# Two attentions with the heads in their own 32 partitions, norm factors behind the products, and some vector work on ScalarE and GpSimd

## The chip, the cores and the metric

The kernel is one program that runs on all 8 cores of one Trainium2 chip, with no exchange between cores. Each core takes 2 of the 16 batch items. The metric is the device time in microseconds (us) of the slowest core.

The engines are named as the profile names them: PE is TensorE (products and transposes, which write to the accumulator banks, PSUM), DVE is VectorE, ACT is ScalarE, POOL is GpSimd, SP issues transfers. Each engine runs its own list of instructions strictly in the written order and waits at semaphores.

## The reference, cut to what matters

Per batch item x and the context have 128 tokens of 256 channels. Four blocks follow one another, each added to x:

```python
x = x + _L0_xattn_ref(_layernorm(x), ctx, ctx)      # P: 8 heads of 16 rows; the keys are the context itself
x = x + _L0_ffn_ref(_layernorm(x), gate, ...)       # M: 8 experts, the best 2 of a token, and a shared one
x = x + _L1_xattn_ref(_layernorm(x), ctx, ...)      # Q: 16 heads of 16 channels
x = x + _L1_ffn_ref(_layernorm(x), weight, ...)     # F: one product, scaled, with a bias

# P, per head (16 rows of 128): softmax over the 256 channels n
qk = jnp.einsum('bdm,bdn->bmn', qh, kh) * scale
ret = jnp.einsum('bmn,bcn->bcm', jax.nn.softmax(qk, axis=-1), vh)
# M, expert e of a token: its score s multiplies the input
h = jax.nn.silu(xb @ w1e.T) * (xb @ w3e.T); oe = h @ w2e.T        # xb = s * xt
hs = jax.nn.silu(xt @ shared_w1.T) * (xt @ shared_w3.T)
# Q: both sides are normed, then softmax over the 128 context tokens
q = rms_norm(linear(x, q_w, q_b), norm_q_w); k_img = rms_norm(linear(ctx, k_img_w, k_img_b), norm_k_img_w)
```

The text branch of Q has fewer keys than its image branch asks for and gives nothing here. The four layer norms are called P, M, Q and F below, as in the kernel; inside Q the keys and the queries have an RMS norm each.

## The kernel before, in words

Nothing loops over tiles. A core has two items, b = 0 and 1, and every function takes b; the calls are written out by hand, one list for each engine (the end of each engine's block), so that one item's work fills the other's gaps. The bank names are `sc0` to `sc3`, `up0`, `up1`, `gen0`, `gen1`: eight banks of 128 x 512 numbers.

**First attention.** The softmax needs each row's maximum, and the output needs the scores the other way round (n on partitions). So the scores are made twice. `score_pair` makes them with the m on partitions, 4 products of 512 columns for each half j; a product takes 32 partitions (2 heads of 16 rows), whose keys ACT has spread over two copies with zeros (`pair_keys`, `pair_queries`). `max_first` on DVE reduces a bank to 2 negated maxima. `max0_split` writes each maximum as two bf16 parts, `turn_max_first` turns them on PE, ACT copies them (`max0_rows`). `again_scores` makes the scores the other way round, `again_max` adds the maxima by two small bf16 products for each bank, `exp_first` on ACT takes the exponential of a bank. `apply_first` multiplies with the values, whose rows hold a one for the denominator; the result is copied, turned, divided and turned back (`raw_first`, `turn_raw_first`, `divide_first`, `turn_back_first`).

**Experts.** `ln_apply('M')` waits for the norm factor from POOL, `turn_norm` turns the normed item, `gate` (PE) makes 8 columns, `exp_gate` (ACT) and `gate` (DVE, ten small instructions) give the two best scores. `routed_up` makes 4 experts at a time for both weights, `tanh_experts` is ACT, `silu` and `hidden` are DVE (`hidden` is 4 instructions of 128 columns), `turn_hidden`, `keep_hidden` and `expert_down` end it. The shared expert has its hidden channels on partitions: `shared` on PE (4 products), `tanh_shared`, `shared_hidden`.

**Second attention.** Keys are made and scaled on DVE (`k_bias`, `scale_keys`), turned and kept. The query gets bias, its RMS factor and weight (`q_bias`, `q1_weigh`), is turned and spread with zeros over two copies by ACT and DVE (`pair_second_queries`). Again scores, 4 maxima, split, turned, copied, again scores with `again_max_second`, in two halves of 2 banks each; `exp_second`, `apply_second` (denominators, then values), `invert_second`, `divide_second`, `output`.

**PE fillers.** `keep_busy`, `busy_for_scores` and `busy_again` are products of zeros that nobody reads. There are 9 at the start, 4 before the first scores, 4 between 9 and 14 us and one later.

**Transfers.** SP loads `xc` (x and context of an item, 256 KB each) and `consts` first; POOL loads the three expert weights with a conversion to bf16, in the order w2, w1, w3.

## Time and profile before

| | us |
|---|---|
| the three runs shown | 75.15, 75.33, 76.09 |
| their median | 75.33 |
| the profiled execution, its own time | 75.89 |
| its span on the slowest core (core 2) | 74.0 |
| spans of the other cores | 72.0 to 73.4 |
| busy on core 2: PE, DVE, ACT, POOL | 63.1, 52.5, 34.4, 16.8 |
| last instruction of DVE ends | 69.8 |

The span runs from a core's first instruction to its last, the end of the stores included. Busy times overlap, since the engines work side by side; PE's is modelled and so above what it really streamed. A "timeline" is the list of instructions in order of time; a "chain" follows the last instruction back to whatever released it. All rows quoted are of core 2 unless said otherwise.

### The profile page before, as it was taken

Reading aid. Unit: us, or ns where it says so; the run is one execution under the profiler, and the core shown is the slowest. Engines: PE = TensorE matmul, PEld = TensorE weight load, DVE = VectorE, ACT = ScalarE, POOL = GpSimd, SP = SyncE. Lnnn points to the kernel's source line nnn. Section 1 sums busy time; section 2 is a strip of 40 time slices with the busy share of each in tenths; the row PEclk is TensorE's granted clock in tenths of the full one; section 3 lists DMA queues with packets and bytes.
Section 4 is the critical chain, followed back from the end, with each engine's and each line's share of the span. In section 5 each row is a group of like instructions: output and inputs, shape, how many; then the busy total and the mean of one; then the engine's idle time right before and its main releaser. Section 6 shows DMA issues by size and latency. Waiting matters only on the chain.

```text
span 74.0 us, 1667 instructions; the slowest of 8 cores (72.0 to 74.0 us)
## 1 busy us (share of the span) xinstructions
PE 63.1 (85%) x618; PEld 39.9 (54%) x618; DVE 52.5 (71%) x152; ACT 34.4 (46%) x89; POOL 16.8 (23%) x45
## 2 busy tenths in 40 slices
PE   3999789699999999999589796989998999988400
PEld 1353132176446658758456473666677776967300
DVE  4544599999333545899999999498873995887500
ACT  0089360269848957156528629411755049022000
POOL 2030919000000080604000592052200000308200
PEclk9999999999999999999999999999999999999995
DMA  0911970289999679810000000000000000000220
GB/s 12 225 35 65 126 300 13 87 165 174 164 155 177 126 208 306 322 43 4 0 0 0 0 0 0 0 9 0 0 0 0 9 0 0 9 0 4 71 73 2
DMA packets 2457, 5.34 MB, mean 72 GB/s; under 512 B 400, under 2 KB 1168, under 8 KB 2448
## 3 DMA queue, kind: packets, MB, share of 16 engines
q1 hardware_dynamic: 2016, 3.65, 18.7%
q0 software_dynamic: 432, 1.57, 12.9%
q8 instruction: 5, 0.08, 0.4%
q14 instruction: 4, 0.03, 0.2%
HBM read 6.54 MB, written 0.26 MB: 92 GB/s over the span
## 4 chain that ended last, share of the span: by engine, by line
PE 52%; DVE 31%; issue 5%; ACT 5%; DVEq 0%; ACTq 0%
PE sc L887 8%; DVE nmax L616 7%; DVE h_tok L695 6%; PE gen L988 5%; PE sc L1110 4%; DVE silu L686 3%; PE sc L963 2%; PE sc L871 2%; PE sc L927 2%; DVE probs L763 2%; PE gen L866 2%; PE up L1155 2%; PE gen L871 2%; ACT probs L476 1%; PE up L1140 1%
## 5 line engine op out<-in xcount | busy, mean ns | idle before, releaser
L616 DVE TENSOR_REDUCE nmax<-sc 128x2 f32<-128x512 f32 x12 | 7.5, 682 | 0.9 <-PE sc L927 0.9
L887 PE MATMUL sc<-idle 128*128 128x512 bf16 x15 | 6.6, 591 | 1.6 <-DVE idle L573 1.2
L927 PE MATMUL sc<-k_pair,xnP 32*128 32x512 f32 x24 | 5.9, 634 | 0.0
L729 DVE TENSOR_REDUCE nmax<-sc 128x4 f32<-128x512 f32 x6 | 3.9, 685 | 1.2 <-PE sc L1099 1.2
L887 PEld LDWEIGHTS sc<-idle 128*128 128x128 bf16 x15 | 2.0, 138 | 4.3 <-issue 2.5
L871 PE MATMUL sc<-kvw,ctxT 128*128 128x256 f32 x16 | 4.1, 380 | 0.0
L988 PE MATMUL gen<-probs,val 128*32 128x256 f32 x64 | 4.1, 384 | 0.0
L963 PE MATMUL sc<-q_pair,xc 32*128 32x512 f32 x12 | 4.0, 636 | 0.0
L296 POOL TENSOR_SCALAR veM<-mvM 128x1 f32<-128x1 f32 x2 | 0.4, 190 | 15.7 <-DVE mvM L558 15.7
L442 ACT ACTIVATE probs<-sc 128x512 f32<-128x512 f32 x6 | 3.3, 601 | 1.2 <-PE sc L974 1.2
L333 POOL TENSOR_TENSOR probs<-x,rows 128x256 f32<-128x256 f32 x2 | 1.5, 730 | 10.3 <-DVE x L756 10.3
L329 POOL TENSOR_TENSOR x_ob<-x,rows 128x256 f32<-128x256 f32 x2 | 1.4, 725 | 9.8 <-DVE x L701 9.8
L963 PE MATMUL up<-q_pair,xc 32*128 32x512 f32 x12 | 3.6, 611 | 0.0
L471 ACT ACTIVATE th<-up,half_score 128x128 f32<-128x128 f32 x8 | 2.3, 368 | 2.7 <-DVE half_score L671 2.7
L442 ACT ACTIVATE probs<-up 128x512 f32<-128x512 f32 x6 | 3.3, 594 | 0.4 <-PE up L974 0.2
L1110 PE MATMUL sc<-q_pair,kT 32*128 32x256 f32 x24 | 3.4, 400 | 0.0
L476 ACT ACTIVATE probs<-sc 128x512 f32<-128x512 f32 x6 | 3.2, 594 | 0.4 <-PE sc L1123 0.4
L433 ACT COPY nmax_rows<-gen 64x128 bf16<-64x128 bf16 x4 | 1.0, 260 | 4.8 <-PE gen L1116 4.8
L400 ACT ACT_TABLE_LOAD x1 | 1.3, 1283 | 4.0 <-DMA consts<-in_consts 4.0
L871 PE MATMUL gen<-qof,x3nT 128*128 128x256 f32 x8 | 2.3, 405 | 0.9 <-ACT x3nT L412 0.9
L871 PEld LDWEIGHTS sc<-kvw,ctxT 128*128 128x128 f32 x16 | 2.8, 190 | 0.4
L406 ACT ACTIVATE q_pair<-xnP,consts 128x256 f32<-128x256 f32 x4 | 2.0, 501 | 1.8 <-DVE xnP L562 1.8
(200 smaller groups left out, 170.1 us busy)
## 6 DMA issues: line engine op xcount, KB each, us to landing
w<-in_w POOLq DMA_DIRECT2D x3, 512.0 KB, 12.8
rows<-in_rows SPq DMA_DIRECT2D x1, 768.0 KB, 5.7
qof<-in_qof SPq DMA_DIRECT2D x1, 768.0 KB, 8.1
xc<-in_xc SPq DMA_DIRECT2D x2, 256.0 KB, 3.8
kvw<-in_kvw SPq DMA_DIRECT2D x1, 512.0 KB, 4.2
small<-in_small SPq DMA_DIRECT2D x1, 264.0 KB, 4.7
rows<-in_rows SPq DMA_DIRECT2D x1, 256.0 KB, 8.9
out_y<-probs SPq DMA_DIRECT2D x4, 64.0 KB, 1.6
```

What stands on the lines that cost most here:

```text
L442: nc.scalar.activation(probs0[b][:, PAIR * g:PAIR * g + PAIR, i, :], again_banks[b][i][g][:, :].rearrange("n (p m) -> n p m", p=PAIR), ACT ...
L471: nc.scalar.activation(th[b][:, e, :], first_banks[k][:, e % 4 * HID:(e % 4 + 1) * HID], ACT.Tanh, scale=half_score[b][:, e:e + 1]).then_i ...
L476: nc.scalar.activation(probs1[b][:, 4 * r:4 * r + 4, :].rearrange("p h t -> p (h t)"), second_banks[b][r][:, :], ACT.Exp).then_inc(exp1, 1)
L616: V.tensor_reduce(nmax0[b][:, j, PAIR * g:PAIR * g + PAIR], score_banks[b][j][g][:, :].rearrange("m (p n) -> m p n", p=PAIR), AX.X, ALU.ma ...
L695: V.scalar_tensor_tensor(h_tok[b][:, e, :], silu2[b][:, e, :], squared[b][:, e:e + 1], third_banks[k][:, e % 4 * HID:(e % 4 + 1) * HID], A ...
L729: V.tensor_reduce(nmax1[b][:, 4 * r:4 * r + 4], second_banks[b][r][:, :].rearrange("p (h n) -> p h n", h=4), AX.X, ALU.max, negate=True).t ...
L871: last = mm(out, xT[:, c, :], w[:, c, :], start=c == 0, stop=c == C - 1)
L887: mm(out[:, 0:columns], idle[:, 0:128], idle[:, 0:columns], start=True, stop=True)
L927: mm(score_banks[b][j][g][:, :], pair_rows(xn["P"][b], g)[:, j * 128:(j + 1) * 128], pair_rows(k_pair[b], g)[:, :, :].rearrange("r p n -> ...
L963: mm(again_banks[b][i][g][:, :], pair_rows(xc[b], g)[:, 1, i * 128:(i + 1) * 128], pair_rows(q_pair[b], g)[:, :, :].rearrange("r p m -> r ...
L988: last = mm(gen[b][32 * t:32 * t + 32, half * D:(half + 1) * D], val0[b][:, i, 4 * half + t, :], probs0[b][:, 4 * half + t, i, :], start=i ...
L1110: mm(second_banks[b][g][:, c * D:(c + 1) * D], pair_rows(kT[b], g)[:, c, :], pair_rows(q1_pair[b], g)[:, c, :, :].rearrange("r p m -> r (p ...
```

## The change

- **Layout.** Each head gets 32 partitions of its own: 16 rows, a 17th row, 15 unused. x comes padded from memory (`xp`), the context as `kp` of 17 rows, whose 17th row is ones; the padding of `k_pad` is zeroed on DVE ahead of its transfers, of which there are 4 for each item, 2 by SP and 2 by ACT. x is loaded once more as `x_res` for the residual.
- **Maximum as a row.** `max_first` writes the maxima into a zeroed tile, whose transpose holds them in the 17th row; `add_maxima` on DVE adds it to the queries. With the ones in the keys' 17th row the product then subtracts the maximum by itself. `max0_split`, `max0_rows`, `again_max`, `pair_keys` and `pair_queries` go. The second attention does the same, with `k_spread` and `q_spread`: the maxima are written straight into `q_spread`, which is turned a second time.
- **Norm factors.** M, the second norm: only the mean is taken off before the products (`center`), the factor stands in the scales of ACT and in the scores. The factors of Q and F were applied behind their products before and still are. New in Q is that the query's RMS factor is multiplied in after the first scores (`scale_queries`).
- **Shared expert.** Tokens on partitions; its two products are in the gate's, now of 264 columns; one transpose (`turn_shared`) and one copy (`keep_shared`) are added.
- **Moved off DVE.** `hidden` of the second four experts: ACT scales the third product (`keep_third`), POOL multiplies (`hidden_late`). `scale_keys` goes to ACT, `center_weights` to POOL after a copy by ACT (`keep_means`).
- **Fillers.** 7 at the start, no other.
- **Order.** All lists are written anew; w1, w3, w2 is the new order of the weights, qof goes ahead of the second half of rows, `y` is stored in 2 transfers and no longer 4.

```diff
-            def max0_split(b):
-            def again_max(b, i, g):
-                for p in range(PAIR):
-                    last = mm(again_banks[b][i][g][:, p * D:(p + 1) * D],
-                              pair_rows(pick, g)[:, p:p + 1].to_broadcast([ROWS_OF, 128]),
-                              pair_rows(nmax0_rows[b], g)[:, :], start=False, stop=p == 1)
+            def add_maxima(b, j):
+                dve.wait_ge(nm0T_out, nth(nm0T_out, b, j + 1))
+                at = q_pad[b][:, :, j * 128:(j + 1) * 128]
+                V.tensor_tensor(at, at, turned_banks[b][j][:, 0:D].rearrange("p (u m) -> p u m", u=C), ALU.add)\
+                    .then_inc(max_added, 1)
+            def turn_max_first(b, j):
+                pe.wait_ge(max0, nth(max0, b, 8 if j else 5))
+                for u in range(C):
+                    last = tr(turned_banks[b][j][:, u * 128:(u + 1) * 128], nmax0[b][:, j, u, :], ident)
+            def stats_first(b):
+                dve.wait_ge(loaded[b], 16)
+                V.bn_stats(stats["P"][b][:, :], xp[b][:, :, :].rearrange("p u c -> p c u")).then_inc(ln_stats["P"], 1)
...
+            def hidden_late(b):
+                pool.wait_ge(silu_done, nth(silu_done, b, 2))
+                pool.wait_ge(third_kept, nth(third_kept, b, 4))
+                P.tensor_tensor(h_tok[b][:, 4:8, :], silu2[b][:, 4:8, :], third[b][:, :, :], ALU.mult)\
+                    .then_inc(hid_late, 1)
+            def keep_third(b):
+                for e in range(4):
+                    nc.scalar.activation(third[b][:, e, :], third_banks[1][:, e * HID:(e + 1) * HID], ACT.Identity,
+                                         scale=squared[b][:, 4 + e:5 + e]).then_inc(third_kept, 1)
...
-                linear(gen[b][:, 0:E], x2nT[b], small[:, :, 0:E]).then_inc(z_out, 1)
+                linear(gen[b][:, 0:E + 2 * HID], x2nT[b], small).then_inc(z_out, 1)
...
+            def scale_queries(b):
+                dve.wait_ge(q_rrms, nth(q_rrms, b, 1))
+                dve.wait_ge(max1, nth(max1, b, 4))
+                V.tensor_scalar(q_spread[b][:, :, 0:USED], q_spread[b][:, :, 0:USED], rrms_q[b][:, :], None, ALU.mult)\
+                    .then_inc(q_scaled, 1)
...
-            keep_busy(9, sc[3])
+            keep_busy(7, sc[3])
             turn_context(0)
-            keep_busy(4, sc[3])
```

**Order, place 1: PE between the first scores and the first product of the values.** Names: `idle` is the fillers' zeros, `probs` the exponentials. Before:

```order
L927 MATMUL sc<-k_pair,xnP 128x512 x2
L887 MATMUL gen<-idle 128x512
L887 MATMUL sc<-idle 128x512
L927 MATMUL sc<-k_pair,xnP 128x512
L963 MATMUL gen<-q_pair,xc 128x512 x2
L927 MATMUL sc<-k_pair,xnP 128x512
L887 MATMUL up<-idle 128x512
L941 MATMUL up<-ident_b,nmax_parts 128x128 x2
L974 MATMUL gen<-nmax_rows,pick 128x256 x4
```

Now:

```order
L1056 MATMUL sc<-k_pad,q_pad 128x256 x3
L1064 MATMUL gen<-consts,nmax_0 128x128 x4
L1056 MATMUL sc<-k_pad,q_pad 128x256 x2
L1076 MATMUL gen<-q_pad,k_pad 128x256
L1076 MATMUL up<-q_pad,k_pad 128x256 x2
L1076 MATMUL gen<-q_pad,k_pad 128x256 x3
```

The fillers and the small products of `pick` are gone; the turned maxima stand ahead of all second scores, four transposes for an item.

**Order, place 2: ACT from the last exponentials of the first attention to item 1's gate.** Names: `ez` is the gate's exponential, `th` the tanh, `hT` the turned hidden values. Before:

```order
L442 ACTIVATE probs_1<-sc 128x2x256 x2
L417 ACTIVATE square_k,ssq_k<-k_tok 128x257
L448 COPY raw_1<-gen 128x512
L412 COPY x2nT<-gen 128x256
L456 CAST x2nT_b<-x2nT 128x256
L417 ACTIVATE square_k,ssq_k<-k_tok 128x257
L452 ACTIVATE ez<-gen 128x8
```

Now, at that place, and the list behind item 1's `ez`:

```order
L506 COPY x2nT<-gen 128x256
L540 ACTIVATE probs_1<-sc 128x2x256 x2
L551 ACTIVATE ez<-gen,rstd_neg 128x8
...
L551 ACTIVATE ez<-gen,rstd_neg 128x8
L560 COPY hT<-up 128x512
L575 COPY h_s<-gen 128x128
L560 COPY hT<-sc 128x512
L511 ACTIVATE k_spread<-k_tok,rrms_k 128x16x16
L570 ACTIVATE th_s<-gen,rstd_half 128x128
L565 COPY w_meansQ<-sc 128x256
L589 ACTIVATE th<-up,masked_r 128x128 x4
L589 ACTIVATE th<-sc,masked_r 128x128 x4
L582 ACTIVATE third<-sc,squared 128x128 x4
```

Item 0's `ez` stands right behind the last exponential, ahead of `raw_1` and of both squares; the stretch behind item 1's `ez` has four kinds of instructions that ACT did not have.

**Order, place 3: DVE in the second attention, item 0's maxima.** Before:

```order
L729 TENSOR_REDUCE nmax_0<-sc 128x4 x2
L738 CAST nmax_parts<-nmax_0 128x2x4
L740 TENSOR_TENSOR nmax_parts<-nmax_0,nmax_parts 128x2x4
L707 SCALAR_TENSOR_TENSOR q_tok<-gen,rstdQ,rows 128x256
L729 TENSOR_REDUCE nmax_0<-up 128x4 x2
```

Now:

```order
L833 TENSOR_REDUCE q_spread_0<-sc 128x4 x2
L833 TENSOR_REDUCE q_spread_0<-up 128x4 x2
L826 TENSOR_SCALAR q_spread_0<-q_spread_0,rrms_q 128x16x17
L812 SCALAR_TENSOR_TENSOR q_tok<-gen,rstdQ,rows 128x256
```

The two halves of two banks are now one whole of four: nothing is turned until all four maxima of an item are there.

## Rows read from the trace of the kernel before

**Rows 1.** Head of the page:
```profile
span 74.0 us, 1667 instructions; the slowest of 8 cores (72.0 to 74.0 us)
```

**Rows 2.** Busy time by stage: stretch, its length, busy us (instructions) by engine:
```profile
7.20:14.00 6.80, 6.07 (x35) 1.78 (x34) 5.72 (x14) 2.08 (x6) 3.86 (x11) 1.00 0.51 132
14.00:28.80 14.80, 14.26 (x155) 8.59 (x156) 8.74 (x20) 11.13 (x24) 1.61 (x4) 1.00 0.87 172
28.80:45.50 16.70, 14.36 (x92) 10.24 (x90) 15.92 (x57) 8.79 (x33) 5.25 (x9) 1.00 0.18 56
45.50:63.00 17.50, 16.59 (x237) 12.15 (x241) 13.25 (x35) 8.45 (x22) 2.02 (x4) 1.00 0.01 2
```

**Rows 3.** Timeline of DVE: start, us, then the instruction:
```profile
3.44 0.43 DVE L556 BATCH_NORM_STATS2 statsP<-xc 128x6 f32<-128x256 f32 x1 [0.77 <-DMA xc<-in_xc]
5.03 0.41 DVE L562 TENSOR_SCALAR xnP<-xc,mvP,rstdP 128x256 f32<-128x256 f32 x1 [0.95 <-POOL rstdP L300]
6.53 0.43 DVE L556 BATCH_NORM_STATS2 statsP<-xc 128x6 f32<-128x256 f32 x1 [1.09 <-DMA xc<-in_xc]
8.30 1.29 DVE L616 TENSOR_REDUCE nmax<-sc 128x2 f32<-128x512 f32 x2 [0.93 <-PE sc L927]
...
29.96 0.17 DVE L650 TENSOR_SCALAR ezp<-ez 128x8 f32<-128x8 f32 x1
30.68 0.64 DVE L659 TENSOR_TENSOR equal<-biased 128x64 f32<-128x64 f32 x1
...
36.73 1.12 DVE L695 SCALAR_TENSOR_TENSOR h_tok<-silu,squared,sc 128x128 bf16<-128x128 f32 x4
37.77 0.16 DVE L650 TENSOR_SCALAR ezp<-ez 128x8 f32<-128x8 f32 x1
38.40 0.23 DVE L659 TENSOR_TENSOR equal<-biased 128x64 f32<-128x64 f32 x1
...
49.28 1.29 DVE L729 TENSOR_REDUCE nmax<-sc 128x4 f32<-128x512 f32 x2
63.63 1.77 DVE L744 RECIPROCAL rec<-sc 128x128 f32<-128x128 f32 x2 [0.36 <-PE sc L1140]
69.03 0.80 DVE L763 SCALAR_TENSOR_TENSOR probs<-sc,rstdF,probs 128x128 f32<-128x128 f32 x2
```

**Rows 4.** Timeline of ACT:
```profile
15.25 1.08 ACT L442 ACTIVATE probs<-gen 128x512 f32<-128x512 f32 x2 [0.48 <-PE gen L974]
36.50 0.59 ACT L460 COPY hT<-up 128x512 bf16<-128x512 bf16 x1
39.66 1.14 ACT L471 ACTIVATE th<-up,half_score 128x128 f32<-128x128 f32 x4 [0.26 <-DVE half_score L671]
```

**Rows 5.** Timeline of PE (most f32 products leave two records each):
```profile
1.18 4.02 PE L887 MATMUL sc<-idle 128*128 128x512 bf16 x9 [1.18 <-DVE idle L573]
7.14 1.14 PE L927 MATMUL sc<-k_pair,xnP 32*128 32x512 f32 x8
...
22.37 0.66 PE L997 MATMUL gen<-consts,raw 128*128 128x128 f32 x4
24.60 1.03 PE L871 MATMUL sc<-kvw,ctxT 128*128 128x256 f32 x4
25.56 1.93 PE L988 MATMUL gen<-probs,val 128*32 128x256 f32 x32
...
55.46 1.17 PE L1099 MATMUL sc<-kT,q_pair 32*128 32x128 f32 x32
```

**Rows 6.** Timeline of PE on core 0:
```profile
5.24 1.03 PE L887 MATMUL sc<-idle 128*128 128x512 bf16 x4
```

**Rows 7.** Timeline of POOL:
```profile
30.52 0.73 POOL L317 TENSOR_TENSOR wqk<-rows 128x256 f32<-128x256 f32 x1
42.96 1.28 POOL L358 TENSOR_TENSOR fw<-qof,rows 128x512 f32<-128x512 f32 x1
```

**Rows 8.** Transfers: tile, queue, count, KB each, median us to landing:
```profile
w<-in_w POOLq DMA_DIRECT2D x3, 512.0 KB, 12.8
```

More of the change, by code:

```diff
@@ L276, in _ @@
             sp.dma_start(ebias[:, :], io["e_b"].to_broadcast([128, E])).then_inc(small_in, 16)
+            for b in range(B):
+                sp.dma_start(x_res[b][:, :], io["x"][b]).then_inc(x_in[b], 16)
             load_rows(K_B, Q_B, kv_rows_in)
@@ L498, in _ @@
             exp_first(0, 1, 3)
[L499 removed]
+            raw_first(0)
             exp_first(1, 0, 0)
@@ L872, in linear, with from_context @@
                 return last
+            def from_context(out, b, w):
+                for c in range(C):
+                    last = mm(out, ctxT[b][:, c, :], w[:, c, :], start=c == 0, stop=c == C - 1)
+                return last
             def weight_means(n, w, bank, free, at):
@@ new lines, in again_second @@
+            def again_second(b):
+                pe.wait_ge(nm1_kept, nth(nm1_kept, b, 1))
+                if b:
+                    pe.wait_ge(nm1b_kept, 1)
+                for v in range(GROUPS):
+                    for g in range(GROUPS):
+                        last = mm(second_banks[b][g][:, v * S:(v + 1) * S], rows_of(kT[b], g)[:, v, :],
+                                  rows_of(qT[b], g)[:, v, :], start=True, stop=True)
+                        if v == GROUPS - 1:
+                            last.then_inc(again1, 1)
@@ new lines, in turn_max_second, with turn_max_half @@
+            def turn_max_second(b):
+                pe.wait_ge(q_scaled, nth(q_scaled, b, 1))
+                for v in range(GROUPS):
+                    last = turn_spread(gen[b], q_spread[b], v)
+                last.then_inc(nm1T_out, 2)
+            def turn_max_half(b, half):
+                if half:
+                    pe.wait_ge(exp1, nth(exp1, 0, 4))
+                pe.wait_ge(q_scaled, nth(q_scaled, b, 1))
+                for v in (2 * half, 2 * half + 1):
+                    last = turn_spread((gen[b], up[1])[half], q_spread[b], v)
+                last.then_inc(nm1T_out, 1)
@@ new lines, in apply_second @@
+            def apply_second(b, g):
+                c, r = g // PAIR, g % PAIR
+                if g == 0:
+                    pe.wait_ge(v_taken, nth(v_taken, b, 1))
+                    pe.wait_ge(zeroed1, B)
+                    pe.wait_ge(ones1, 2)
+                pe.wait_ge(exp1, nth(exp1, b, g + 1))
+                for v in range(GROUPS):
+                    last = mm(dens[b][c][32 * v:32 * v + 32, :], ones_pair[:, r:r + 2, :], probs1[b][:, GROUPS * g + v, :],
+                              start=r == 0 and (b == 1 or c == 0), stop=r == PAIR - 1, skip_group_check=True)
+                if r == PAIR - 1:
+                    last.then_inc(den1, 1)
+                for v in range(GROUPS):
+                    last = mm(products[b][c][32 * v:32 * v + 32, :], val1[b][:, c, v, r:r + 2, :],
+                              probs1[b][:, GROUPS * g + v, :], start=r == 0 and (b == 1 or c == 0),
+                              stop=r == PAIR - 1, skip_group_check=True)
+                if r == PAIR - 1:
+                    last.then_inc(pv1, 1)
@@ L1152, in output, with output_whole @@
+            def output_whole(b):
+                pe.wait_ge(att1T_kept, nth(att1T_kept, b, 2))
+                for n in range(2):
+                    for c in range(C):
+                        last = mm(outs[b][n], att1T[b][:, c, :], qof[:, 1, c, n * S:(n + 1) * S],
+                                  start=c == 0, stop=c == C - 1)
+                last.then_inc(o_out, 2)
             def output(b, c):
                 pe.wait_ge(att1T_kept, nth(att1T_kept, b, c + 1))
+                if c == 0:
+                    pe.wait_ge(exp1, nth(exp1, b, 4))
@@ L1322, with by_head @@
     }
-    xc = np.stack([a["x"], a["ctx_2048"]], axis=2)
+    def by_head(t, rows, rest):
+        out = np.full((t.shape[0], GROUPS, rows, C, D), rest, t.dtype)
+        out[:, :, 0:HD] = t.reshape(-1, C, GROUPS, HD, D).transpose(0, 2, 3, 1, 4)
+        return out
+    each_core = {"xp": by_head(a["x"], ROWS_OF, 0.0).reshape(-1, 128, C, D),
+                 "kp": by_head(a["ctx_2048"], USED, 1.0), "x": a["x"]}
     nc = bacc.Bacc("TRN2", target_bir_lowering=False, num_devices=CORES)
     shared = {name: np.ascontiguousarray(v) for name, v in shared.items()}
-    feeds = [{"in_xc": np.ascontiguousarray(xc[B * core:B * (core + 1)]),
+    feeds = [{**{f"in_{name}": np.ascontiguousarray(v[B * core:B * (core + 1)]) for name, v in each_core.items()},
               **{f"in_{name}": v for name, v in shared.items()}} for core in range(CORES)]
```

983 lines of the change are left out of this document (499 added, 484 removed).

## The prediction

> **What bounds the kernel now.** First the head of the page: a span of 74.0 us on core 2, the slowest [rows 1]. The profiled execution took 75.89 us, 0.56 above the median of 75.33; the sum is made in the span and the difference taken off the median. Next the busy time by stage [rows 2]. From 28.8 to 45.5 us DVE is busy 15.9 of 16.7: it bounds the experts. From 7.2 to 14 it is busy 5.7 of 6.8 (maxima), and from 14 on PE is, 14.3 of 14.8 and 16.6 of 17.5, though its busy time is modelled and ACT has 11.1 of 14.8 there. So no single engine is to be relieved: I follow the hand-offs in DVE's timeline [rows 3]. The landmarks there are the first maximum at 8.30, item 0's gate at 29.96, item 1's at 37.77, the first maximum of the second attention at 49.28, the last reciprocals at 63.63, and DVE's end at 69.03 + 0.80 = 69.83. ACT's first exponential is at 15.25 [rows 4]. For each I work out when the new lists reach it.
>
> **Start to first maximum: 8.30 becomes 7.5.** The first half of x lands as before, at 3.44. The statistics read twice as many elements: between 0.43 and 0.86, I take 0.70. From the end of the old ones (3.87) to the normed row (5.03) are 1.16 for aggregate and POOL; without the aggregate about 0.95. Norms start at 5.1 and, being two of 0.41, end at 5.9. ACT no longer spreads keys and queries. The keys are the third and later transfers of a queue whose third one now lands at 6.53 [rows 3]; they are far smaller, so between 3.9 and 6.5, I take 5.2. Four transposes follow (0.66 at full clock [rows 5], twice that at half), then the first bank's scores: PE is ready to hand over between 6.9 and 8. DVE has also to do item 1's statistics first, 6.53 + 0.70 = 7.2 if x of item 1 lands as now, which has more ahead of it. I take 7.5, between 6.8 and 9.
>
> **First exponential: 15.25 becomes 14.4.** Eight maxima 0.61 apart (two take 1.29 and overlap a little [rows 3]) and the small fill end at 12.6; the norm of item 1, now 0.41 on DVE, is ACT's. The split (two small steps), bf16 turn and ACT copy go; in their place is a transpose pair (0.3) and an add of 256 elements (0.42): 13.35. Four heads run side by side in PE: four products of 512 columns took 1.14 with the drain [rows 5], so eight of 256 take the same, and the first bank is ready after 1.05. Gain 0.85. What POOL and DVE memset instead of before is about the same and hidden ahead of 3.44.
>
> **Item 0's gate: 29.96 becomes 26.6, the largest gain.** ACT's 16 exponentials, 0.54 each [rows 4], are 8.6. Between the items it waits 2.1: item 0's last exponential ends at 18.9, the second half of its value products takes 1.0 (half of 1.93 [rows 5]), item 1's first bank 1.05. Six exponentials end at 24.2. Meanwhile item 0 goes through its copy on ACT, turn, division, turn back, the key products of both items (2 x 0.9 [rows 5]), residual, statistics and mean only: DVE ends at 24.45, because it no longer waits for POOL's factor, about 1 us. Transpose and copy to 25.2, two more exponentials to 26.35; the joint gate and shared product of 264 columns (0.9, like the pair in [rows 5]) ends at 26.2 beside them. Its exponential is next on ACT, where before item 1's value products, the raw copy and both squares stood ahead of it. DVE's gate starts at 26.6: 3.4 earlier.
>
> **Experts: 37.77 becomes 35.2, and 49.28 becomes 47.2.** DVE loses in this stretch two `hidden` of 1.12, two key scalings, the centering of Q, and the spreading of queries, some 4.5 in all. But item 1's gate needs, in this order, value products, routed products, the two tanh groups (1.14 each [rows 4]) and the new `keep_third` on ACT (four of the same size, 1.14), then transpose, copy and gate product: 35.2. From there ACT is the bound. Its list has seven copies of 512 columns at 0.59 [rows 4], three of them the keys' and queries', which were smaller before (4.1); three instructions of 128 columns at 0.285, a quarter of 1.14 (0.9); two of 256, in between, at 0.4 (0.8); two key scalings at 0.5 (1.0); two tanh groups and item 1's `keep_third` (3.4). That is 10.2, with 0.4 for two short waits: the queries are kept at 45.9. Sixteen score products take 1.05 (1.17 with drain [rows 5]). So 2.6 of the gain is left at item 1's gate and 2.1 at the maxima. POOL's two `hidden_late` (1.28 by the one product of that size [rows 7]) lie beside ACT's work; I cost them at nothing while POOL is not late by more than 0.5. If DVE's relief went to nobody, this stretch would be even; the rest is due to the earlier gate alone.
>
> **Second attention: 69.83 becomes 67.1.** Four maxima (2.45), scaling (0.35), four transposes (0.6), a copy (0.59): item 0's second scores can start at 51.4 but stand behind item 1's queries, 51.65. Sixteen products of 128 columns (1.05) replace eight of 256 and the bf16 ones; exponentials at 52.9, no earlier than now, since the work is no longer cut in two halves. Item 1's maxima end at 56.4, its turned maxima at 57.7, its scores at 58.85, its exponentials at 61.1, and as each bank's value products follow its exponential, only 0.6 stands behind the last: 61.7. The second reciprocal of item 1 starts there, where the pair now starts at 63.63 [rows 3] and takes 1.77; division, output, residual, statistics of both items, POOL's factor and three last additions follow to 67.1. The stores behind 69.83 (74.0 less that, 4.2) I leave as they are: two transfers, not four, might save up to 1.
>
> **Sum.** 69.83 less 67.1 is 2.7. Profiled 75.89 less 2.7 is 73.2; on the median 75.33 it is **72.6 us**, 3.6% faster. My landmarks carry some 0.5 each way in the start and 0.7 in the experts: 71.3 to 73.9.
>
> **Rivals.**
> **A, TensorE at the lower clock (slower).** The first nine fillers came every 0.45 us (4.02 for nine [rows 5]), on core 0 the last four every 0.26 (1.03 [rows 6]): the first is the level of 1.2 GHz, the second that of 2.4. PE was kept filled from 1.2 us until the rise, and four fillers stood between the first scores. Now it has nothing from about 4 to 5.2, and between 7.5 and 13 it has some 3.5 us of work where it was busy 6.1 of 6.8 [rows 2]. If it falls back or never rises there, the products on the path up to item 0's gate double: two first banks (2 x 0.85), two halves of value products (2.0), turns (0.6), keys and gate (2.7), less what ACT hides (about 1): +5.9, 78.5 us. It decides once four heads' 512 columns take about 2 us and no longer 1.14. Against: 28.8 to 45.5 has idle time too (14.4 busy of 16.7) and kept a granted clock of 1.00. Chance 0.10. The Trainium skill (TensorE: Matmul & The Clock Gate, What's actually happening) says that the slow level is the default and activity lifts it, and would side with A wherever the gaps are long enough.
> **B, w2 late (no change).** w2 was the first weight, now it is issued behind `rms_k(0)`, at 29. With the 12.8 us of [rows 8] it lands at 41.8; `expert_down(0)` wants it at 38.3. That delays item 0's x by 3.4, of which ACT's queue hides 0.5: 75.5 us. Against: that 12.8 was shared by three, and now nothing else is in flight. Chance 0.12.
> **C, POOL and the DVE in each other's way.** With POOL's product of 256 elements running (30.52 to 31.25 [rows 7]) a DVE step of 64 elements took 0.64, without it 0.23 [rows 3]. POOL gets four products of 512, and item 1's gate factor stands behind `hidden_late(0)`, with nothing to spare. Each hit costs 0.4 to 1.3, two or three of them 1.4: 74.0 us. Chance 0.15. The Trainium skill (GPSIMD Engine Reference, Specifications) names the cause, SBUF interfaces shared when a DVE instruction has two SBUF inputs; the silu and hidden steps have one operand in PSUM and would be free of it.
> **D, more than the forecast.** Keys land at 4.5, the clock is up as on core 0, the store tail shrinks by 1: 70.8 us. Chance 0.12.
> That the change doesn't do what it says holds in part: the factors of Q and F were behind the products already, and I count nothing for them.
>
> **Chances.** The forecast has 0.51. About 2% either way is what a measurement tells: faster is below 73.8, slower above 76.8. Faster: 0.46 of the forecast, D, and 0.09 of C, 0.67. Slower: A and 0.02 of B, 0.12. Within: 0.21. The range is 70.8 to 75.8: it leaves out A and little at the low end.
>
> **What would show it.** Right: first maximum near 7.5, item 0's gate near 26.6, ACT nearly without idle time from 35 to 46, first maximum of the second attention near 47.2, DVE's end near 67. Wrong: the second scores of four heads above 1.3 (A), PE waiting for w2 (B), POOL products well over 1.3 or DVE steps of 64 elements over 0.4 in the gates (C), or ACT with gaps of a microsecond in the experts, which would mean that I missed a hand-off there.

## The result, and the profile after

| | before | changed |
|---|---|---|
| median of four runs each, us | 75.34 | 95.66 (94.77 to 97.08) |
| ratio | | 1.263, 95% interval 1.250 to 1.277 |
| profiled execution, its span | 75.89, 74.0 | 95.5, 93.6 (core 7; others 89.0 to 93.2) |

The change made the kernel 26% slower; the forecast was 72.6 us. Some executions of a kernel run some per cent longer on the cores of one die: the ratios leave them out, the medians don't, and the profiles of e2, e5, e12, e13 and e14 below are of such executions. The landmarks of the forecast, in the profiled executions (the last four columns are repaired kernels that come below):

| | before | forecast | changed, core 7 | 16-row transfers (e2), core 1 | rows full (e8), core 1 | POOL gated (e16), core 3 | e16, core 6 |
|---|---|---|---|---|---|---|---|
| first maximum | 8.30 | 7.5 | 14.05 | 9.54 | 9.19 | 8.06 | 9.83 |
| first exponential | 15.25 | 14.4 | 25.91 | 19.39 | 16.31 | 15.41 | 16.95 |
| item 0's gate | 29.96 | 26.6 | 42.79 | 35.68 | 29.72 | 28.83 | 30.36 |
| item 1's gate | 37.77 | 35.2 | 51.69 | 44.58 | 38.62 | 37.13 | 38.66 |
| second attention's maxima | 49.28 | 47.2 | 65.66 | 58.47 | 51.27 | 49.05 | 50.59 |
| DVE's end | 69.83 | 67.1 | 91.43 | 79.98 | 72.78 | 70.56 | 72.10 |
| span | 74.0 | | 93.6 | 82.2 | 75.0 | 72.8 | 74.3 |

Core 2 of before, core 7 of changed and core 6 of e16 are the slowest of their executions; core 1 of e2 and core 3 of e16 are the quickest (e2's spans reach 89.6), so a kernel's time is read from the ratios below, and differences between these columns of a microsecond or two can be those of the cores.

Of the 23 us that the changed kernel misses its forecast by, 6.5 are there at the first maximum, 11.5 at the first exponential, 16.2 at item 0's gate. So the start is read first. TensorE's timeline, core 7 (start, us, engine, line, operation, tiles, rows contracted * rows of output, count, idle time before and its end):

```profile
0.89 3.17 PE L1004 MATMUL sc<-idle 128*128 128x512 bf16 x7 [0.89 <-POOL idle L404]
10.86 1.09 PE L1013 MATMUL gen<-consts,k_pad 128*128 128x128 f32 x4 [6.80 <-DMA k_pad<-in_kp]
11.87 2.11 PE L1056 MATMUL sc<-k_pad,q_pad 17*128 17x256 f32 x16
...
16.76 1.09 PE L1013 MATMUL up<-consts,k_pad 128*128 128x128 f32 x4 [1.96 <-DMA k_pad<-in_kp]
...
30.53 1.93 PE L1089 MATMUL gen<-probs,val 128*32 128x256 f32 x16
...
36.27 0.66 PE L1098 MATMUL gen<-consts,raw 128*128 128x128 f32 x4
```

Two things stand here. TensorE waits 6.80 us for the keys' transfers of item 0, and 1.96 more for those of item 1. And four transposes take 1.09, four of the same form 0.66 later: sixteen first scores take 2.11 where I had reckoned with 1.05 and a drain. DVE's timeline of the same core shows who else is late:

```profile
12.15 0.70 DVE L682 BATCH_NORM_STATS2 statsP<-xp 128x6 f32<-128x512 f32 x1 [5.90 <-DMA xp<-in_xp]
14.05 2.48 DVE L726 TENSOR_REDUCE nmax<-sc 128x2 f32<-128x512 f32 x4 [1.20 <-PE sc L1056]
...
42.79 0.17 DVE L753 TENSOR_SCALAR ezp<-ez 128x8 f32<-128x8 f32 x1 [1.55 <-ACT ez L551]
...
51.69 0.19 DVE L753 TENSOR_SCALAR ezp<-ez 128x8 f32<-128x8 f32 x1 [0.73 <-ACT ez L551]
...
65.66 1.29 DVE L833 TENSOR_REDUCE q_spread<-sc 128x4 f32<-128x512 f32 x2
```

ACT's first exponential, DVE's last instruction and SP's stores, each from that engine's timeline of core 7, answer to [rows 3, 4]:

```profile
25.91 1.08 ACT L540 ACTIVATE probs<-gen 128x512 f32<-128x512 f32 x2 [6.36 <-PE gen L1076]
```

```profile
90.82 0.61 DVE L883 SCALAR_TENSOR_TENSOR probs<-up,rstdF,probs 128x128 f32<-128x128 f32 x2 [0.32 <-POOL rstdF L331]
```

```profile
90.53 1.27 SPq L317 DMA_DIRECT2D out_y<-probs  x2
```

From DVE's end to the span's end are 2.2 us, and were 4.2. Item 1's x, which came at 6.53 before [rows 3], comes at 12.15. The windows of core 7 (length, busy time of PE, its weight loads, DVE, ACT, POOL, granted clock, DMA share, GB/s) give the clock:

```profile
10.00:30.00 20.00, 17.17 (x108) 13.26 (x108) 11.31 (x21) 4.79 (x10) 3.88 (x14) 0.50 0.78 184
30.00:36.00 6.00, 6.00 (x53) 2.63 (x50) 1.28 (x3) 2.29 (x5) 0.00 (x0) 0.58 0.27 93
36.00:52.00 16.00, 15.11 (x116) 9.93 (x111) 10.76 (x35) 11.33 (x33) 7.56 (x19) 1.00 0.20 35
52.00:66.00 14.00, 11.48 (x92) 8.54 (x91) 9.73 (x27) 8.69 (x28) 5.12 (x7) 0.88 0.01 2
...
72.00:80.00 8.00, 6.87 (x90) 5.54 (x86) 3.27 (x6) 2.24 (x7) 0.55 (x1) 0.57 0.01 2
80.00:92.00 12.00, 9.51 (x132) 8.31 (x132) 7.73 (x17) 2.81 (x6) 2.99 (x6) 0.86 0.04 12
```

From 10 to 30 us the granted clock is 0.50, the level of 1.2 GHz, and it falls again later; [rows 2] stood at 2.4 GHz. (On some cores the recorded clock reads 1.00 where the products last as long as here; the durations are then the better witness.)

**Why the keys are late.** A key transfer is 17 rows of 2 KB. In the packet records of core 0, the 68 packets of ACT's four transfers last 84 ns each and start 80 or 160 ns apart, never more than two at once, over 11.5 us: they run almost in single file. In the kernel with 16 rows 64 packets are done in 4.0 us, up to 13 at once. The Trainium skill (DMA: Bandwidth & Descriptors, Why a DMA increments its semaphore by 16 and not by 1) states that a transfer uses the largest number of engines up to 16 that divides the slowest dimension of both its sides. By that rule 17 rows get one engine, 16 or 32 rows sixteen, and these records agree.

### The profile page after: what moved, and what is told of

Its sections match the earlier page's. It is cut to its first block, busy times and chain, and to the rows that moved or that the text cites. A ratio compares the mean times of both kernels' runs of the same rounds, so it can differ in the third digit from the quotient of the medians.

```text
span 93.6 us, 1752 instructions; the slowest of 8 cores (89.0 to 93.6 us)
## 1 busy us (share of the span) xinstructions
PE 74.3 (79%) x645; PEld 52.9 (56%) x645; DVE 50.9 (54%) x120; ACT 35.8 (38%) x92; POOL 26.5 (28%) x62
## 3 DMA queue, kind: packets, MB, share of 16 engines
q1 hardware_dynamic: 2088, 4.05, 14.5%
## 4 chain that ended last, share of the span: by engine, by line
PE 52%; DMA 14%; DVE 13%; ACT 7%; POOL 5%; issue 3%; SPq 1%; POOLq 1%; DVEq 1%; ACTq 0%
DMA k_pad<-in_kp 14%; PE sc L1056 5%; PE gen L983 5%; PE gen L1089 4%; PE sc L1237 4%; PE up L1076 4%; PE sc L1197 3%; PE gen L1242 3%; PE sc L1076 2%; PE sc L1208 2%; ACT th L589 2%; ACT probs L594 2%; PE gen L1076 2%; PE sc L988 2%; PE gen L1032 2%
## 5 line engine op out<-in xcount | busy, mean ns | idle before, releaser
L1056 PE MATMUL sc<-k_pad,q_pad 17*128 17x256 f32 x48 | 9.5, 662 | 0.0
L1056 PEld LDWEIGHTS sc<-k_pad,q_pad 17*128 17x128 f32 x48 | 6.3, 318 | 1.1 <-issue 0.7
L1076 PE MATMUL up<-q_pad,k_pad 17*128 17x256 f32 x24 | 6.1, 558 | 0.0
L1237 PE MATMUL sc<-probs,ones_pair 128*32 128x128 f32 x64 | 5.0, 388 | 0.7 <-ACT probs L594 0.7
L401 POOL TENSOR_TENSOR probs<-x,rows 128x256 f32<-128x256 f32 x2 | 1.5, 740 | 13.4 <-DVE x L863 13.4
L1197 PE MATMUL sc<-kT,qT 17*128 17x128 f32 x40 | 4.3, 308 | 0.8 <-ACT probs L594 0.8
L1076 PEld LDWEIGHTS up<-q_pad,k_pad 17*128 17x128 f32 x24 | 4.5, 279 | 0.2 <-issue 0.2
L1076 PE MATMUL gen<-q_pad,k_pad 17*128 17x256 f32 x16 | 4.4, 659 | 0.0
L1197 PEld LDWEIGHTS sc<-kT,qT 17*128 17x128 f32 x40 | 3.7, 214 | 1.2 <-ACT probs L594 1.0
L1004 PE MATMUL sc<-idle 128*128 128x512 bf16 x7 | 3.2, 630 | 0.9 <-POOL idle L404 0.9
L1242 PE MATMUL gen<-probs,val 128*32 128x128 f32 x48 | 3.7, 396 | 0.0
```

Of the source, the lines that this page charges most:

```text
L1004: mm(out[:, 0:columns], idle[:, :].to_broadcast([128, 128]), idle[:, :].to_broadcast([128, columns]), start=True, stop=True)
L1056: last = mm(score_banks[b][j][g][:, u * D:(u + 1) * D], rows_of(q_pad[b], g)[:, u, j * 128:(j + 1) * 128], rows_of(k_pad[b], g)[:, u, :], ...
L1076: last = mm(again_banks[b][i][g][:, u * D:(u + 1) * D], rows_of(k_pad[b], g)[:, u, i * 128:(i + 1) * 128], rows_of(q_pad[b], g)[:, u, :], ...
L1197: last = mm(second_banks[b][g][:, v * S:(v + 1) * S], rows_of(qT[b], g)[:, v, :], rows_of(kT[b], g)[:, v, :], start=True, stop=True)
L1237: last = mm(dens[b][c][32 * v:32 * v + 32, :], ones_pair[:, r:r + 2, :], probs1[b][:, GROUPS * g + v, :], start=r == 0 and (b == 1 or c == ...
L1242: last = mm(products[b][c][32 * v:32 * v + 32, :], val1[b][:, c, v, r:r + 2, :], probs1[b][:, GROUPS * g + v, :], start=r == 0 and (b == 1 ...
```

## The experiments

Every ratio is to runs of the kernel before on the same chip in the same hour, so where a few per cent matter ratios are compared, not medians; a difference of ratios times 75.3 us is called "by the ratios" below. Three kernels have no ratio on record.

| kernel | median, us | ratio (95%) |
|---|---|---|
| changed | 95.66 | 1.263 (1.250 to 1.277) |
| e1: 32 rows a transfer | 90.61 | 1.187 (1.172 to 1.202) |
| e2: 16 rows a transfer | 90.20 | 1.184 (1.171 to 1.198) |
| e3: 17 rows, 30 fillers | 96.32 | no ratio |
| e4: before with the transfers | 85.50 | 1.123 (1.117 to 1.129) |
| e5: e2, 15 fillers | 87.49 | 1.153 (1.143 to 1.163) |
| e6: e5, 12 more between scores | 104.64 | 1.382 (1.372 to 1.392) |
| e7: before, 7 fillers | 76.93 | 1.013 (1.008 to 1.017) |
| e8: e5, 32 rows contracted | 77.84 | 1.026 (1.016 to 1.037) |
| e9: e5, products grouped | 88.20 | no ratio |
| e10: e8, products grouped | 79.68 | 1.052 (1.043 to 1.061) |
| e11: changed, 32 rows contracted | 89.07 | no ratio |
| e12: e8, 7 fillers | 81.09 | 1.050 (1.043 to 1.056) |
| e13: e8, POOL's order | 78.19 | 1.014 (1.009 to 1.019) |
| e14: e13, 8 fillers ahead of the keys | 79.63 | 1.028 (1.023 to 1.034) |
| e15: before, two stores | 73.92 | 0.972 (0.966 to 0.978) |
| e16: e13, POOL waits for the gate | 76.04 | 1.000 (0.996 to 1.004) |

### The transfers: e1, e2, e4

```diff
 # e1
-    k_pad[b][ROWS_OF * g:ROWS_OF * g + USED, :, :]     # 17 rows
+    k_pad[b][ROWS_OF * g:ROWS_OF * (g + 1), :, :]      # 32 rows, padded by the host
 # e2
+    k_pad[b][ROWS_OF * g:ROWS_OF * g + HD, :, :]       # 16 rows
-    V.memset(k_pad[b][:, :, :], 0.0)
+    V.memset(k_pad[b][:, :, :], 1.0)
```

> The changed kernel with 32 rows in each key transfer instead of 17: as many transfers, same queues, nearly twice the bytes. Theory 1 (a transfer of 17 rows runs on one DMA engine, one of 32 rows on many): the keys land near 5.5 us instead of 10.8, the first maximum comes at 7.5 to 9 us instead of 14, the time falls by 6 us or more, to 84 to 89. Theory 2 (the keys are late because eight transfers wait their turn on two queues, whatever their rows): with twice the bytes no better, first maximum at 14 us or later, time 95 to 98. Theory 3 (most of the loss is TensorE's lower clock): first maximum earlier, but the rest as slow, time 89 to 92.

> The changed kernel with 16 rows in each key transfer; the 17th row, the ones, comes from the fill, which now writes ones. Theory 1 (one DMA engine for 17 rows): one row less lets the transfer use many engines, first maximum at 7.2 to 8.5 us, time as with 32 rows or 0.5 better, 84 to 88. Theory 2 (eight transfers wait their turn): 16/17 of the wait, first maximum at 13.5, time 94 to 95. Theory 3 (clock): first maximum early, time 89 to 92.

Twice the bytes, or one row less, and both give back the same: the number of rows counts and not the bytes or the number of transfers. Theory 2 falls. Theory 1 is right about the keys and wrong about the time (84 to 89 and 84 to 88): 90.6 and 90.2 are what theory 3 had, that most of the loss is the lower clock. TensorE's timeline of e2, core 1, and behind it DVE's:

```profile
6.34 1.09 PE L1013 MATMUL gen<-consts,k_pad 128*128 128x128 f32 x4 [2.29 <-DMA k_pad<-in_kp]
7.36 2.11 PE L1056 MATMUL sc<-k_pad,q_pad 17*128 17x256 f32 x16
```

```profile
9.54 2.48 DVE L726 TENSOR_REDUCE nmax<-sc 128x2 f32<-128x512 f32 x4 [1.88 <-PE sc L1056]
```

The keys are there at 6.3, 4.5 us earlier than in the changed kernel, but the products last as long as there, so the rate is still the lower one (this is a core whose recorded clock reads 1.00) and most of the loss stays.

e4 takes the eight 17-row transfers alone, into a tile nobody reads, into the kernel before.

> The kernel before, with the changed kernel's eight 17-row transfers added at the same places in SP's and ACT's lists, into a tile that nobody reads. Theory 1: they hold one DMA engine for about 11 us, so item 1's x and context, which have a share on that engine, land at about 12 instead of 6.5 us, and the weights behind them follow; the first maximum of item 0 hardly moves, item 1's scores come 4 to 5 us later; time 78 to 81 us. Theory 2: item 1's loads are late by the same queueing, but its packets would be on all engines; time alike. If the transfers cost only their bytes (270 KB): 75 to 76.5 us.

It lost more than I expected, 12%. My words that the first maximum hardly moves were wrong: it came at 14.66, since DVE's list has item 1's statistics ahead of the maxima, and these waited for x (core 4):

```profile
13.92 0.43 DVE L566 BATCH_NORM_STATS2 statsP<-xc 128x6 f32<-128x256 f32 x1 [5.82 <-DMA xc<-in_xc]
14.66 1.28 DVE L626 TENSOR_REDUCE nmax<-sc 128x2 f32<-128x512 f32 x2
```

Nothing in this run waits for the added transfers themselves. What loads beside them comes late, and with it everything behind it in the lists. TensorE, left waiting, also fell: on core 4 the granted clock is 0.50 from 20 to 28 us, so part of the 12% is the clock's.

### The fillers: e3, e5, e6, e7

```diff
 # e3: keep_busy(30, sc[3]) on the changed kernel.  e5, on e2:
-            keep_busy(7, sc[3])
+            keep_busy(13, sc[3])
             turn_context(0)
+            keep_busy(2, sc[3])
 # e6, on e5, in score_first, ahead of a bank's first product:
+                    if b or j:
+                        keep_busy(1, score_banks[b][j][g])
 # e7, on the kernel before: keep_busy(9, ...) becomes 7, all others go
```

> The changed kernel with its 17-row transfers, but 30 fillers at the start instead of 7, so that TensorE streams until the keys are there. Theory 1 alone (only the late keys cost): the first maximum stays at 14 us, the time at 94 to 97. Theory 3 (the clock that falls in the wait costs most): first maximum near 13.3, the second scores of four heads in 1.1 us instead of 1.93, item 0's first exponential 2 us earlier or more, time 88 to 91. If both hold, the clock's share shows here and the keys' in the 32-row kernel: each alone gives back less than half of the 23 us that the change missed its forecast by.

> The 16-row kernel with TensorE kept streaming up to the first scores: 13 fillers before the context's transposes and 2 behind them, instead of 7. The 16-row kernel had its first maximum at 9.5 us, TensorE idle for 2.3 us before it, and products at half rate until 27. Theory A (the lower clock, entered in that idle time, is what is left of the loss up to the gate): four heads' scores in 1.17 us and not 2.11, first exponential near 16 us and no longer 19 to 20, item 0's gate at 29 to 31 instead of 35.7, time 84 to 86. Theory B (the new order itself is slow, whatever the clock): the rate rises but the gate comes at 33 or later, time 88 to 90. Possible as well: the rate falls back between the scores, where TensorE waits for the maxima; then the gate is at 33 to 35 and the next kernel is better by 2 us or more.

> The same with one more filler in front of each of the 12 banks of first scores that wait for something, as the kernel before had in part. Theory A: the rate stays high to 27 us, item 0's gate at 28.5 to 30.5, time 82 to 85. Theory B: as the kernel without them, plus 0 to 1 us for the fillers' own time.

> The kernel before with 7 fillers at the start and no other, as the changed kernel has them: that part of the change alone. Theory A: its TensorE has 2 us without work ahead of the first scores and falls to half rate there until about 20 us; the gate of item 0 comes 3 to 5 us later than 29.96, time 79 to 82. Theory B: the fillers were of no use, time 74.5 to 76.5. The 1.5 us that they took themselves could come back in either case.

e3 kept the rate up to the first scores (sixteen products in 1.17 on every core), and it fell in the wait for item 1's keys (granted clock 0.50 from 14 to 20 us): no gain. With the keys on time (e5) the fillers gave 0.031 of 75.3, 2.4 us: less than theory A hoped, since the rate fell again at 12 us; item 0's gate at 34.2 is the third case of that expectation. In e7 the first scores took 2.09 and no longer 1.14 on five of the eight cores; four of them were back at the higher rate by 14 us, core 4 at 19. The fillers were worth 1.3% there, less than theory A had and, at 76.9 us, a little more than theory B. So neither theory is right as I put it: what differs is that the old list climbs back by itself and the new one doesn't.

e6 is the worst kernel of all, 17 us slower than e5 where I had 0 to 1 slower or some 3 to 5 faster. TensorE, core 1:

```profile
11.37 0.61 PE L1004 MATMUL up<-idle 128*128 128x512 bf16 x1
11.91 1.22 PE L1058 MATMUL up<-k_pad,q_pad 17*128 17x256 f32 x2
13.06 0.61 PE L1004 MATMUL up<-idle 128*128 128x512 bf16 x1
13.60 1.21 PE L1058 MATMUL up<-k_pad,q_pad 17*128 17x256 f32 x2
```

A filler takes all 128 rows of the array. The products of the four heads, which lie in four strips of it and run side by side, stop for it, and the two products of one bank then run one after the other: 1.7 us a bank. Twelve of them cost 17 us, and the granted clock was 0.50 all the same, on core 1 from 14 to 36 us.

### The rows contracted: e8, e11, e12, with e9 and e10

```diff
 # e8, on e5; e11, on the changed kernel; e12, on e2
             def rows_of(t, g):
-                return t[ROWS_OF * g:ROWS_OF * g + USED]
+                return t[ROWS_OF * g:ROWS_OF * (g + 1)]
 # e9, on e5, and e10, on e8: the first attention's score products in groups
-            score_first(0, 0, 0, 0), (1, 0), (2, 0), (0, 1), (1, 1), (2, 1), (3, 0), (3, 1)
+            score_first(0, 0, 0, 0), (1, 0), (2, 0), (3, 0), (0, 1), (1, 1), (2, 1), (3, 1)
 ...
```

The 15 rows more are zeros in the queries; nothing else differs between e5 and e8, and a product has as many columns.

> The kernel with 16-row transfers and a filled start, but every score product of both attentions contracts all 32 rows of a head's group and not 17 (the other rows are zeros in the queries, so the sums are the same). Theory A (TensorE falls to half rate behind 12 us because what it does there is thin: products of 17 rows of 128): four heads' products stay at 1.17 us to 27, item 0's gate 2 us or more earlier than 33.9, time 83 to 86. Theory B (it falls because of gaps and of single products, whatever their rows): no change, 87 to 88.

> The kernel with 16-row transfers and a filled start, 17 rows contracted, but the products of the first attention written in groups of four heads (or two) side by side and no longer scattered over two stages. Theory C (the scattered order lets heads follow each other in the same rows of the array, so TensorE streams half of what it could): second scores of four heads in 1.2 to 2.1 us, first exponential 1 us earlier than 17.9, gate at 31 to 33, time 84 to 86. Against it: no change or up to 1 us slower, since grouped products wait for the last of their banks.

> Both edits at once, 32 rows and groups of four. Theory A: as with 32 rows alone. Theory C: as with the groups alone. If both count: 81 to 84. If neither does: 87 to 88, and the half rate up to 26 us has another cause, which the granted clock and the busy time by stage must show.

The sixteen first scores, still at the higher rate, last the same with either number of rows, in e5 and in e8 (core 1):

```profile
8.07 1.17 PE L1056 MATMUL sc<-k_pad,q_pad 17*128 17x256 f32 x16
```

```profile
7.95 1.17 PE L1056 MATMUL sc<-k_pad,q_pad 32*128 32x256 f32 x16
```

So 17 rows are not slower by themselves; what differs is the rate that follows. Windows of core 1, first e5, then e8 (the granted clock is the third number from the end):

```profile
10.00:14.00 4.00, 3.87 (x29) 2.55 (x28) 3.90 (x10) 1.66 (x4) 2.07 (x10) 0.78 1.02 205
14.00:20.00 6.00, 5.84 (x41) 4.84 (x44) 4.00 (x8) 1.91 (x4) 0.00 (x0) 0.50 0.95 164
20.00:28.00 8.00, 8.00 (x73) 4.67 (x69) 3.12 (x6) 3.13 (x7) 0.00 (x0) 0.63 0.78 259
```

```profile
10.00:14.00 4.00, 3.18 (x29) 2.07 (x28) 4.00 (x9) 1.67 (x4) 1.87 (x9) 1.00 0.88 168
14.00:20.00 6.00, 5.83 (x63) 4.38 (x66) 5.66 (x11) 3.29 (x7) 0.00 (x0) 1.00 0.94 160
20.00:28.00 8.00, 8.00 (x80) 5.17 (x72) 3.40 (x10) 4.83 (x11) 0.96 (x2) 1.00 0.77 258
```

and the first value products of item 0, in e5 and in e8, the same core:

```profile
22.54 1.94 PE L1089 MATMUL gen<-probs,val 128*32 128x256 f32 x16
```

```profile
19.54 1.07 PE L1089 MATMUL gen<-probs,val 128*32 128x256 f32 x16
```

One edit, and the clock stays at the level of 2.4 GHz: 9.6 us by the ratios, the largest single part of the loss, and 5 us more than theory A had (77.8, not 83 to 86). Theory A holds here: behind the same start, products of 17 rows let it fall while TensorE is shown 97% busy (5.84 of 6.00), products of 32 rows don't, though the 15 rows more hold zeros. By what measure the chip decides is not shown. Grouping alone (e9) is not settled, its runs lie from 85.9 to 94.5; on e8 it costs 2 us (e10). Theory C falls.

> The changed kernel with one edit: the score products contract 32 rows and not 17. Transfers of 17 rows and 7 fillers as they are. If the thin products are the larger part and act by themselves: the keys are as late (first maximum at 14 us), but the rate rises by about 20 us and stays: 84 to 87 us. If the late keys hold the rate down whatever the products (TensorE idles 6.8 us and again 2): 90 to 94. If the two add up like in the runs so far (8 to 10 us for the rows): 86 to 87.

> 16-row transfers and 32 contracted rows, with the 7 fillers of the changed kernel and not 15. If the start's fillers still matter: half rate from 6.3 to about 12 us, first maximum at 9.5 us and no longer 8.6, 79 to 80.5 us. If full products bring the rate up by themselves: 77.5 to 78.5, like the filled one; the kernel before lost 1.2 us when its fillers were taken out.

e11 against the changed kernel: the rows alone are worth 6.6 us of median while the keys are late, and the late keys 8.0 once the rows are full (e11 to e12); by each kernel's fastest run it is 7.0 and 8.2. At 89.1 us e11 lies between the first two cases of its expectation. The two parts don't simply add: 16-row transfers alone gave 5.5 of median, both together 14.6. Nor are full rows enough once the rate is down: in e11 core 4 still has a granted clock of 0.54 from 20 to 28 us at 7.98 of 8.00 busy, and in e4 (core 4) the old list, whose score products contract 32 rows, stays low until 28 us. e12 against e8: the 8 fillers at the start are worth 1.8 us by the ratios. That is the first case of its expectation, near its upper end: the full rows do not make the fillers needless.

### POOL and the gates: e13, e16, e14

```diff
 # e13, on e8, POOL's list
+            zeros(1), spread_zeros(1)        # from behind root_multiples(0) and rms_k(0)
             rsqrt('M', 0)
 ...
             query_weights()
+            last_weights()
             rsqrt('M', 1)
-            hidden_late(0)
             root_multiples(1)
+            hidden_late(0)
             spread_key_ones(1)
-            last_weights()
 # e14, on e13, in turn_keys behind its waits
+                if b == 0:
+                    keep_busy(8, kv_banks[0])
```

> The kernel with 16-row transfers, filled start and 32 contracted rows (77.8 us), with POOL's list reordered: the fills for item 1 at 12 us, the product of the last weights behind the query weights, item 1's norm multiples ahead of the late hidden product. Theory C (POOL's queue and the port it shares with DVE hold item 1's gate): the wait of 1.04 us for rstd_neg goes, DVE's small steps at item 1's gate fall from 0.94 and 1.11 to about 0.2, the values of the gate come 2 to 2.7 us earlier, time 75.3 to 76.5. Against: the path runs over TensorE and ACT there, then less than 0.8 us is gained, 77.0 to 77.8.

> The kernel with 16-row transfers, filled start, 32 rows and POOL's new order, where POOL in addition waits for the last step of item 0's gate before it makes the query weights and the product of the last weights. Theory C (shared port): masked_r of item 0 back from 1.82 to 0.2 to 0.35 us, item 1's gate 1.0 to 1.6 us earlier than 38.95, time 1 to 1.6 us less than the kernel without the wait: about as the kernel before, ratio 0.995 to 1.005. Against it: masked_r short, but item 1's gate moves by less than 0.5, since TensorE's key products and ACT's list set it.

In e8, core 5, ACT waits 1.04 us at item 1's gate for POOL's `rstd_neg`, and DVE's small steps of item 1's gate run into POOL's products (POOL's rows behind DVE's):

```profile
38.62 0.94 DVE L758 TENSOR_TENSOR biased<-score,ebias 128x8 f32<-128x8 f32 x1
40.45 1.11 DVE L771 SCALAR_TENSOR_TENSOR masked<-rank,score 128x8 f32<-128x8 f32 x1
```

```profile
38.28 1.26 POOL L437 TENSOR_TENSOR fw<-qof,rows 128x512 f32<-128x512 f32 x1
40.27 1.27 POOL L385 TENSOR_TENSOR qof<-qof,w_meansQ 128x512 f32<-128x512 f32 x1 [0.72 <-ACT w_meansQ L565]
```

8 elements a partition take 0.94 and 1.11 us instead of 0.17. e13 freed that gate, and ACT's wait for `rstd_neg` is gone; but its moved product met item 0's instead (core 2), and item 1's gate came no earlier, so e13 gained 0.9 us by the ratios, within their intervals:

```profile
31.04 1.82 DVE L774 TENSOR_SCALAR masked_r<-masked,rstdM 128x8 f32<-128x8 f32 x1
```

```profile
30.84 0.76 POOL L373 TENSOR_TENSOR wqk<-rows 128x256 f32<-128x256 f32 x1
31.57 1.26 POOL L437 TENSOR_TENSOR fw<-qof,rows 128x512 f32<-128x512 f32 x1
```

e16 adds `pool.wait_ge(squares_done, nth(squares_done, 0, 1))` ahead of both, the last step of item 0's gate. Core 3 (the step takes 0.23 on all eight cores, and took 1.81 or 1.82 on all eight in e13):

```profile
30.52 0.23 DVE L775 TENSOR_SCALAR masked_r<-masked,rstdM 128x8 f32<-128x8 f32 x1
```

Item 1's gate then comes 8.3 us after item 0's and the second attention 11.9 after that; in e8 it was 8.9 and 12.7. From e8 to e16 it is 2.0 us by the ratios (1.026 to 1.000); theory C as written for e16 holds, 1.0 us of it by the wait alone. The rest, e13's part, is POOL's order, in which its lateness and the contention are not told apart.

> The same with 8 fillers ahead of item 0's key transposes, where TensorE then has nothing for 1.7 us and fell to a granted clock of 0.79 between 44 and 52. Theory: the rate stays up, item 1's expert product comes 1 to 2 us earlier, 0.8 to 1.8 us faster than the kernel without them. Against: the fillers' own 1.7 us stand in the way of the transposes or of item 0's queries, 0 to 1 us slower.

e14 lost 1.0 us against e13. In e13's profile seven of eight cores had a clock of 1.00 without the fillers: the fall that I saw in e8 (0.79 from 44 to 52 us on core 2) was no longer there to mend.

### The stores: e15

```diff
-                for n in range(2):
-                    sp.wait_ge(y_done, nth(y_done, b, n + 1))
-                    sp.dma_start(io["y"][b][:, n * S:(n + 1) * S], y[b][:, n * S:(n + 1) * S]).then_inc(stored[b], 16)
+                sp.wait_ge(y_done, nth(y_done, b, 2))
+                sp.dma_start(io["y"][b], y[b]).then_inc(stored[b], 16)
```

> The kernel before with one edit: each item's result is stored in one transfer of 128 KB and no longer in two of 64. In its own trace 4.2 us lie between DVE's end and the span's end, in the changed kernel's 2.2. If the number of stores makes that: the tail falls to 2.2 to 2.7 us, time 73.5 to 74.3, faster than both kernels. If the difference comes from elsewhere (the last addition in one piece and later): 75 to 76.

DVE ends at 69.27 (69.83 in [rows 3]), and SP waits 1.6 us for the stores (3.3 in the trace of before); DVE's timeline and SP's waits, core 1:

```profile
68.47 0.80 DVE L762 SCALAR_TENSOR_TENSOR probs<-sc,rstdF,probs 128x128 f32<-128x128 f32 x2
```

```profile
SPq L286 <- DMA out_y<-probs: 1.6, 1, 1.6
```

The span ends 2.4 us behind DVE and no longer 4.2. The kernel before with this one part of the change is faster than both: 73.9 us, ratio 0.972. A row of a transfer is also twice as long here; whether that or the number of transfers counts is not shown.

## Why the prediction was wrong

- **The start: the step that failed first.** I wrote of the keys "they are far smaller, so between 3.9 and 6.5, I take 5.2". They were ready at 10.86. I priced the transfers by their bytes, and their row count set the time. No rival held it. Price: 6.0 us by e2, 8 us of median with full rows. And 5.2 was too early even so: with 16 rows TensorE still waits for the keys until 5.8 to 7.6 on six of e16's cores, and the first maximum, put at 7.5, comes between 8.04 and 9.83.
- **Rival A, the clock, given 0.10 and 5.9 us.** Its test was "the second scores of four heads above 1.3". Those are not in one row, but one of their products takes 0.63 to 0.65, where e8 has 0.37, and the first scores took 2.11: the lower clock came. But the cause that I gave, the fillers and the gap ahead of the scores, is the smaller part (2.4 us by e5, 1.8 by e12). The larger, 9.6 us, was in a step I didn't price at all: I took 256 columns as 256 columns, whether 17 or 32 rows stand behind them. That is right for one product at a given clock (1.17 in e5 and in e8) and wrong for the clock that follows.
- **First exponential.** I took 6.9 us from first maximum to first exponential. With both mended it is 7.1 to 7.7 (e16); in the changed kernel 11.9. That term was sound once its clock was.
- **Item 0's gate, 12.2 us behind the first exponential.** Measured 13.4 in e16 and in e8: 1.2 us too little, the mis-sized term of the largest gain. I let DVE end its mean at 24.45, 10.05 behind the first exponential. In e8 (core 5) it ends at 26.66, 10.8 behind: the division is done at 24.16, and the turn back starts only at 24.62, behind item 1's second scores in TensorE's list. The transposed copy then ends 0.9 behind the mean where I had 0.75, and the product of 264 columns 1.3 behind the copy where I had 1.0. Of the forecast's 3.4 us gained here, 1.3 are real: before, the gate came 14.7 behind the first exponential.
- **Experts: 8.6 and 12.0.** Measured 8.3 and 11.9 in e16: right, but for a wrong reason. ACT is not the bound, it has gaps, up to 1.7 and 2.3 us in the changed kernel. **Rival C** came too: on the repaired kernel (e8 to e16) it cost 2.0 us, a little more than the 1.4 I gave it; its share in the change as made was not run.
- **Rival B, w2 late:** did not come; `expert_down(0)` waited for no transfer.
- **Second attention: 19.9 us, measured 21.5.** I had item 1's second reciprocal start at its last exponential plus 0.6. In e16's list the second pair of its score banks waits for item 0's exponentials (0.64), and its maxima go through a turn and two copies: in e13 (core 2) its exponentials end 15.0 us behind the attention's first maximum, where I had 13.9, and the last reciprocal starts 15.8 behind it, where I had 14.5.
- **The tail:** "might save up to 1" saved 2.0. With the 1.3 us at item 0's gate it was the part that helped, and I left it out of the sum.

Taken together, by ratios against 75.3: 6.0 for the transfers, 2.4 for the fillers, 9.6 for the rows, 2.0 for POOL make 20 of the 23 us, each taken with the ones ahead of it mended; in another order the shares would differ, as e11 shows. The other 3 are the gain that never came: on e16's slowest core DVE ends at 72.10 against 67.1, 5.0 late (2.3 in the start, 1.2 at item 0's gate, 1.6 in the second attention, the rest near nothing), and the tail gives 2.0 back. The landmarks show these shares, but no experiment took one away. That e16 only equals the kernel before, with a tail 2 us shorter, says that its other stages together lose 2 us.

## What to carry to other kernels

Look at the number of rows of a small transfer before its bytes: 17 rows took longer than 32, and what shares the queue waits too. When a product gets thinner, don't price it by its columns at the old rate; a TensorE that the profile shows busy can fall to the lower clock, and a filler of 128 rows between products that run side by side is no cure. And try a large change part by part: here one small part, two stores for four, was worth 3%, and the change with it in still cost 26.

## What the runs showed that I had not expected

- Products of 17 contracted rows, 97% busy: granted clock 0.50 from 14 to 20 us (e5). Of 32 rows, 15 of them zeros, same list: 1.00 (e8).
- A 128-row filler between strips costs about 1.4 us a bank in e6 (17 us for twelve) and not its own 0.26 or 0.45.
- A DVE step of 8 elements took 1.82 us beside POOL products of 256 and 512 elements, 0.23 without (e13, e16). The Trainium skill (GPSIMD Engine Reference, Specifications) says that the SBUF interfaces are shared with VectorE, with contention for DVE instructions in a 2-port mode or with two SBUF inputs. `biased` and `masked` agree, they read two SBUF tiles (0.94 and 1.11 us in e8); `masked_r` reads one tile and a factor a partition, and was hit hardest. Whether it ran in such a mode no run here shows.
